# Four-stage token mixer on one core: loads in groups on two queues, the last batch's attention in two groups of heads

## The chip, the cores and the metric

The kernel runs on one core of one Trainium2 chip. The metric is the device time of one launch in microseconds, the median of the timed runs.

## The reference, cut to what matters

The input is x of 8 batches of 512 tokens of 128 numbers. Four layers follow one another; each adds its result to x, and a layer norm closes each.

```python
x = _layernorm(x + L0_attn(x))  # delta rule
#   q, k, v = h @ Wq, h @ Wk, h @ Wv;  k / |k|;  v = ema(v)
#   S = S + b_t (v_t - S k_t) k_t^T;  o_t = S q_t;  then Wo, a gated MLP
x = _layernorm(x + L0_ffn(x))   # per token: 16 heads of 8 attend to each other
#   att = softmax(q . k over the heads of one token);  att @ v;  then 8 mixed experts
x = _layernorm(x + L1_attn(x))  # gated scan: state = g_t * state + k_t v_t^T; q_t state
x = _layernorm(x + L1_ffn(x))   # 8 heads of 16 over the 512 tokens
#   attn = softmax(q k^T * scale);  attn @ v;  four nested projections
```

## The kernel before, in words

The 512 tokens of a batch are 4 tiles of 128. Each engine runs four streams of steps, A to D, one for each layer; each stream takes its 8 batches in turn. The order in which an engine takes the steps of its streams is written out as a string (`PE_ORDER`, `ACT_ORDER`, `DVE_ORDER`, `POOL_ORDER`, `SP_ORDER`; `pipeline`, line 467): a letter is the next step of that stream, up to its `yield`. `S` is a step of the setup. In PE's string `F` is a filler: a product of the identity with itself into a bank that nobody needs (`idle`, line 1673). The strings come from a planner with costs; the engines run them as fixed queues, with semaphores for what is not yet there. PE's string has 905 fillers. Several batches are under way at once: while D works on one batch, C works on the next and A and B on later ones; the last stage D runs alone.

The start. SP issues the load of the first input, then the 12 loads whose names begin with `L0_attn` (`first_loads`, line 521, semaphore `w_first`), then the 35 others (`w_others`). ACT, DVE and PE wait for all of `w_first` before anything else (lines 751, 996, 1358). DVE folds the norms' weights into the matrices. POOL makes the identity, then runs its string, which begins `ASASA`: the reset of stage A's inverse, the masks (`build_masks`, line 551), `rms_rstd` of the first batch (line 589: mean square to its root's reciprocal), `build_others` (line 578, it fills `k_stack`), the key norm (line 625).

Stage A inverts triangular matrices by doubling: DVE copies halves under a mask (`take_half`, line 1068; `inv1` to `inv5`, `invT1` to `invT6` below), PE multiplies, ACT copies. Stage B's attention in one token stands on POOL and DVE: POOL multiplies queries with keys (line 652, 4 instructions a tile) and probabilities with values (line 663), DVE sums (lines 1155, 1175) and multiplies with the reciprocal of the sum of probabilities (line 1181, two inputs from SBUF).

Stage D has 8 heads of 512 x 512 scores. Queries and keys are split in three bf16 parts and stacked over partitions: ACT and POOL make the parts (lines 938 to 951, 714 to 721), SP spills them to DRAM in two DMAs (line 510) and, once both have landed, loads them back in 6 DMAs for the queries and 6 for the keys (line 516). For each head and tile PE multiplies rows of scores (`s_ps`, 32 products with three banks of `psD`), and DVE takes the negative maximum of each (line 1306). When all 32 are there, four DVE instructions split the maxima in three parts (lines 1310 to 1317); PE turns them (8 shifts, line 1631) and ACT copies them into rows of `q_stack` (line 956). So a second set of 32 score products (`scores`, line 1635) comes with the maximum taken off; ACT takes the exponential of each (line 969), and after each four of them PE adds values (`v_aug`, lines 1655 to 1658). Then come two copies `oT`, a division, the projection, the last norm and the store.

## Time and profile before

| what | us |
|---|---|
| median of 3 timed runs | 1133.21 |
| lowest and highest | 1125.42, 1143.19 |
| the profiled execution, its time | 1141.23 |
| its span from the first to the last instruction | 1139.5 |
| PE, DVE, POOL, ACT busy | 1027.8, 758.2, 685.4, 544.6 |

Times in the rows are from the span's start. Busy times of PE overlap somewhat, since products are pipelined and their ends are modelled. An fp32 product is two records, a bf16 product one; a few records of products are missing. `PEclk` is TensorE's granted clock as a share of 2.4 GHz.

### The profile page before, as it was taken

How to read it: one execution, taken by the hardware profiler on the slowest of the kernel's cores; microseconds unless marked ns; L12 is line 12 of the kernel's file. 1: busy time of each engine (PE TensorE's matmuls, PEld its weight loads, DVE VectorE, ACT ScalarE, POOL GpSimd, SP SyncE). 2: the span in 40 equal slices, each digit the busy share in tenths (PEclk: the TensorE clock that was granted, in tenths of full speed). 3: DMA queues.
4: the chain of work that ended last, by engine and by line, in shares of the span. 5: the costliest groups of instructions: out<-in, count | busy, mean ns of one | idle time of the engine just before them, and what ended most of it. 6: DMA issues, size and time to landing. Idle time of an engine off the chain costs nothing.

```text
span 1139.5 us, 19306 instructions
## 1 busy us (share of the span) xinstructions
PE 1027.8 (90%) x7081; PEld 813.8 (71%) x7115; DVE 758.2 (67%) x1700; ACT 544.6 (48%) x1434; POOL 685.4 (60%) x822
## 2 busy tenths in 40 slices
PE   2698789969979998999999998989999999999997
PEld 1596687858756876678667775876778786886874
DVE  2313864884888489865987697859886984871441
ACT  2124135225546535753585367645674347237144
POOL 9204945966489538962798289836983897202100
PEclk9699899989999899989999999999999999999999
DMA  4000000001400140005000400050005000400500
GB/s 81 23 11 1 1 10 1 1 1 38 56 1 2 42 61 1 1 11 93 1 1 36 68 1 1 4 100 1 1 1 93 1 1 29 65 1 1 93 1 10
DMA packets 32334, 26.98 MB, mean 24 GB/s; under 512 B 5040, under 2 KB 30192, under 8 KB 32240
## 3 DMA queue, kind: packets, MB, share of 16 engines
q1 hardware_dynamic: 32240, 25.75, 12.8%
q8 instruction: 56, 0.92, 0.3%
q14 instruction: 38, 0.31, 0.1%
HBM read 17.35 MB, written 8.39 MB: 23 GB/s over the span
## 4 chain that ended last, share of the span: by engine, by line
PE 59%; DVE 16%; POOL 12%; issue 6%; ACT 6%; DVEq 0%; another core or an unknown queue 0%; ACTq 0%; POOLq 0%
PE psA L1346 29%; PE psD L1346 12%; PE psC L1346 9%; PE psB L1346 6%; DVE neg_max L1306 5%; POOL prod L652 3%; DVE acc L1233 1%; DVE bn L1055 1%; DVE space_a L1071 1%; POOL space_c L446 1%; PE psA L1351 1%; POOL space_c L448 1%; ACT x L748 1%; DVE score L1155 1%; PE psC L1351 1%
## 5 line engine op out<-in xcount | busy, mean ns | idle before, releaser
L1346 PE MATMUL psA<-ident 128*128 128x128 f32 x1810 | 260.4, 280 | 0.6 <-DVE space_a L1071 0.3
L1346 PEld LDWEIGHTS psA<-ident 128*128 128x128 f32 x1810 | 245.8, 195 | 19.6 <-issue 5.3
L748 ACT ACTIVATE space_d<-psD 128x512 f32<-128x512 f32 x264 | 145.8, 600 | 60.9 <-PE psD L1346 35.8
L652 POOL TENSOR_TENSOR prod<-qkv 128x512 f32<-128x512 f32 x128 | 163.5, 1304 | 17.8 <-DVE qkv L1146 17.8
L663 POOL TENSOR_TENSOR prod<-score,qkv 128x512 f32<-128x512 f32 x128 | 161.7, 1296 | 8.9 <-ACT score L748 8.9
L1306 DVE TENSOR_REDUCE neg_max<-psD 128x1 f32<-128x512 f32 x256 | 157.4, 678 | 12.7 <-PE psD L1346 12.5
L599 POOL TENSOR_TENSOR var_eps<-mv,eps_ln 128x4 f32<-128x4 f32 x32 | 6.4, 201 | 210.3 <-DVE mv L1060 210.3
L1346 PE MATMUL psC<-space_c 128*128 128x128 f32 x608 | 88.9, 285 | 9.0 <-POOL decay L450 7.1
L1346 PE MATMUL psA<-space_a 128*128 128x128 f32 x576 | 81.0, 290 | 17.0 <-DVE space_a L1071 14.4
L1346 PEld LDWEIGHTS psA<-space_a 128*128 128x128 f32 x576 | 75.0, 202 | 25.6 <-DVE space_a L1071 11.6
L1346 PEld LDWEIGHTS psC<-space_c 128*128 128x128 f32 x608 | 78.5, 195 | 20.7 <-POOL decay L450 13.2
L1346 PE MATMUL psD<-k_stack,q_stack 96*128 96x512 bf16 x256 | 85.5, 383 | 2.5 <-DVE neg_max L1306 2.2
L1155 DVE TENSOR_REDUCE score<-prod 128x128 f32<-128x1024 f32 x64 | 76.5, 1205 | 8.1 <-POOL prod L652 8.0
L1175 DVE TENSOR_REDUCE attn_tok<-prod 128x64 f32<-128x1024 f32 x64 | 76.3, 1205 | 7.7 <-POOL prod L663 7.6
L1346 PE MATMUL psD<-q_stack,k_stack 128*128 128x512 bf16 x222 | 74.7, 385 | 6.8 <-ACT q_stack L748 2.3
L1233 DVE SCALAR_TENSOR_TENSOR acc<-psB,mix,acc 128x128 f32<-128x128 f32 x256 | 70.0, 343 | 6.8 <-PE psB L1346 5.8
L748 ACT ACTIVATE q_stack<-psD 32x512 bf16<-32x512 f32 x64 | 33.7, 582 | 79.1 <-PE psD L1346 78.8
L1346 PE MATMUL psD<-space_d,v_aug 128*32 128x512 f32 x512 | 66.5, 603 | 0.6
L1346 PE MATMUL psB<-experts,hTB 128*128 128x256 f32 x256 | 66.0, 387 | 0.2 <-DVE lg_sub L1210 0.2
L748 ACT ACTIVATE space_a<-psA 128x512 f32<-128x512 f32 (+1 forms) x64 | 37.9, 595 | 57.2 <-PE psA L1346 53.5
L628 POOL TENSOR_TENSOR xx<-x_in,delta 128x512 f32<-128x512 f32 x8 | 10.2, 1275 | 85.2 <-DVE delta L1126 85.2
L1346 PEld LDWEIGHTS psD<-q_stack,k_stack 128*128 128x128 bf16 x256 | 22.0, 98 | 54.4 <-ACT space_d L748 45.1
(272 smaller groups left out, 2116.4 us busy)
## 6 DMA issues: line engine op xcount, KB each, us to landing
parts<-qk_part SPq DMA_DIRECT2D x16, 384.0 KB, 2.3
q_stack<-parts SPq DMA_DIRECT2D x48, 128.0 KB, 4.3
k_stack<-parts SPq DMA_DIRECT2D x48, 128.0 KB, 7.5
x_in<-in_L_attn_x SPq DMA_DIRECT2D x8, 256.0 KB, 3.4
out<-y SPq DMA_DIRECT2D x8, 256.0 KB, 2.4
experts<-in_L_ffn_We SPq DMA_DIRECT2D x1, 512.0 KB, 8.4
w_L_attn_Wq<-in_L_attn_Wq SPq DMA_DIRECT2D x2, 64.0 KB, 2.3
w_L_attn_Wk<-in_L_attn_Wk SPq DMA_DIRECT2D x2, 64.0 KB, 2.2
```

Of the source, the lines that this page charges most:

```text
L446: engine.tensor_tensor(pairs(flat_q, m)[:, :, 1, :], pairs(flat_q, m)[:, :, 1, :], blocks[:, :, 0, :].broadcast_to([P, many, m]), ALU.mult)
L448: engine.tensor_tensor(pairs(flat_k, m)[:, :, 0, :], pairs(flat_k, m)[:, :, 0, :], blocks[:, :, 1, :].broadcast_to([P, many, m]), ALU.mult)
L652: gp.tensor_tensor(prod_qk(j)[:, some], q[:, some], k[:, some], ALU.mult).then_inc(qk_done.sem, 1)
L663: gp.tensor_tensor(prod_pv(j)[:, some], p[:, some], v[:, some], ALU.mult).then_inc(pv_done.sem, 1)
L748: return nc.scalar.activation(out, in_, func, **more)
L1055: last = ve.bn_stats(bn[:, i, j, :], y[:, j, :])
L1155: ve.tensor_reduce(score[:, j % 2, some], prod_qk(j)[:, some], AX.X, ALU.add).then_inc(dve_b.sem, dve_b.inc())
L1175: last = ve.tensor_reduce(attn_tok[:, j, some], prod_pv(j)[:, some], AX.X, ALU.add)
L1233: ve.scalar_tensor_tensor(out=acc[:, j, :], in0=psB[:, n % 2, (2 * i + e) * D:(2 * i + e + 1) * D], scalar=mix[:, j, first + e:first + e + ...
L1306: ve.tensor_reduce(neg_max[:, j, h:h + 1], bank(psD, n % 3), AX.X, ALU.max, negate=True).then_inc(max_done.sem, 1)
L1346: return pe.matmul(out, lhsT, rhs, start=start, stop=stop)
L1351: last = pe.transpose(to[:, j, :], x[:, j, :], ident[:, :])
```

## The change

Loads: SP now loads the first input and 4 of the first weights, ACT at its start 3 more (together `w_first`); the other 5 of `L0_attn` follow on SP with a semaphore of their own, `w_next`. ACT begins with the squares of the first input; the waits for the weights move to the steps that use them. The folding of `w_gate` and `w_up` moves from DVE's start into a setup step of its own, first in DVE's string.

Maxima: in every batch their parts are now made for 4 heads at a time, after 16 and after 32 maxima. In the last batch (`groups_together` false) PE makes 16 row products, 4 shifts and the first 4 scores; the other 16 row products, in two banks of `psB`, alternate with the scores of the first group; then come the other 4 shifts and the scores of the second group.

Key stack: in the last batch the 6 loads of the keys' stack are issued by ACT, after the end of batch 6's exponentials, and no longer by SP after the queries' 6.

All strings but their beginnings are new. PE's has 886 fillers for 905; up to the last batch's first row product 781 for 786, behind it 105 for 119. Between the last projection of stage C (`hv`) and that product they are 59 for 67: 7 before the turn of batch 6's `oT` became 15, 48 right before the row products became 25. PE's first 289 letters, ACT's first 101 and POOL's first 70 are as before, and DVE's first 119 but for the new first letter. In batch 1 DVE's string had `take_half` of `inv4` and `invT4` after the multiply of line 1181 for tile 1, and now has them before it; POOL's had the last step of stage C's decay right before the products of line 652 for tiles 2 and 3, and now has a last product of line 663 between.

```diff
-CHAINED = {"a": 5, "b": 26, "c": 7, "d": 7}
+CHAINED = {"a": 5, "b": 26, "c": 7, "d": 10}
...
 PE_ORDER = (
...
 ACT_ORDER = (
...
 DVE_ORDER = (
...
 POOL_ORDER = (
...
 SP_ORDER = (
...
-        w_first, w_others = sem("w_first"), sem("w_others")
+        w_first, w_next, w_others = sem("w_first"), sem("w_next"), sem("w_others")
...
-        neg_parted = sig("neg_parted")
+        neg_parted = sig("neg_parted", 2)
...
-        first_loads = [n for n in loads if n.startswith("L0_attn")]
+        sp_first = ["L0_attn_Wk", "L0_attn_beta_w", "L0_attn_beta_b", "L0_attn_Wq"]
+        act_first = ["L0_attn_norm1_w", "L0_attn_Wv", "L0_attn_alpha_logit"]
+        next_loads = [n for n in loads if n.startswith("L0_attn") and n not in sp_first + act_first]
...
-        FIRST_LOADED, OTHERS_LOADED = 16 * len(first_loads), 16 * len(other_loads)
+        FIRST_LOADED, NEXT_LOADED = 16 * len(sp_first + act_first), 16 * len(next_loads)
+        OTHERS_LOADED = 16 * len(other_loads)
...
+        def max_bank(b, n):
+            return bank(psD, n % 3) if groups_together(b) or n < 16 else bank(psB, n % 2)
+        def shift_bank(b, h):
+            return bank(psD, h % 3) if groups_together(b) or h < HALF else bank(psB, h % 2)
+        def groups_together(b):
+            return b < B - 1
+        def stacks(b):
+            return (q_stacks[:, b % 2], Q_PARTS), (k_stacks[:, b % 2], K_PARTS)
+        def k_by_act(b):
+            return b == B - 1
         def prod_qk(j):
...
-                for i, (to, parts) in enumerate(((q_stacks[:, b % 2], Q_PARTS), (k_stacks[:, b % 2], K_PARTS))):
+                for i, (to, parts) in enumerate(stacks(b)):
+                    if i and k_by_act(b):
+                        break
...
-            for name in first_loads:
+            for name in sp_first:
...
+            for name in next_loads:
+                sp.dma_start(*loads[name]).then_inc(w_next, 16)
...
             def fire(out, in_, func, **more):
...
+            for name in act_first:
+                act.dma_start(*loads[name]).then_inc(w_first, 16)
...
-            act.wait_ge(w_first, FIRST_LOADED)
-            fire(alpha[:, :], cols["L0_attn_alpha_logit"][:, :], ACT.Tanh, scale=0.5).then_inc(act_ready, 1)
-            act.wait_ge(ready_a, 1)
...
+                if not later(b):
+                    act.wait_ge(w_first, FIRST_LOADED)
+                    fire(alpha[:, :], cols["L0_attn_alpha_logit"][:, :], ACT.Tanh, scale=0.5).then_inc(act_ready, 1)
...
+                if not later(b):
+                    act.wait_ge(ready_a, 1)
...
-                    if i == 0:
+                    if i == 0 or k_by_act(b):
...
+                if k_by_act(b):
+                    act.wait_ge(spilled.sem, spilled.at(b))
+                    act.wait_ge(sT_ps.sem, sT_ps.at(b - 1, 0))
+                    to, parts = stacks(b)[1]
+                    for n, part in enumerate(parts):
+                        act.dma_start(to[n * HD2:(n + 1) * HD2, :, :],
+                                      parts_dram[1, :, part, :].rearrange("(h d) t -> d h t", d=HD2)
+                                      ).then_inc(stacked.sem, 16)
...
             def stream_d(b):
-                for h in range(NH2):
-                    act.wait_ge(maxT_ps.sem, maxT_ps.at(b, h + 1))
-                    fire(q_stacks[STACK:P, b % 2, h, :], psD[STACK:P, h % 3, :], ACT.Copy).then_inc(q_aug.sem, 1)
-                    yield
+                def shifts(heads):
+                    for h in heads:
+                        act.wait_ge(maxT_ps.sem, maxT_ps.at(b, h + 1))
+                        fire(q_stacks[STACK:P, b % 2, h, :], shift_bank(b, h)[STACK:P, :], ACT.Copy
+                             ).then_inc(q_aug.sem, 1)
+                        yield
...
                 def heads_out(a):
...
+                yield from shifts(range(NH2 if groups_together(b) else HALF))
...
+                    if s == NT and not groups_together(b):
+                        yield from shifts(range(HALF, NH2))
+                        heads_out(0)
+                        yield
...
-                    if s == NT:
+                    if s == NT and groups_together(b):
...
-            for name in ("L0_attn_w_gate", "L0_attn_w_up"):
-                fold(name, "L0_attn_norm2_w")
...
             def lay_out_weights():
+                dve.wait_ge(w_next, NEXT_LOADED)
+                for name in ("L0_attn_w_gate", "L0_attn_w_up"):
+                    last = ve.tensor_scalar(mats[name][:, :], mats[name][:, :], cols["L0_attn_norm2_w"][:, :], None,
+                                            ALU.mult)
+                last.then_inc(ready_a, 1)
+                yield
...
-                    ve.tensor_reduce(neg_max[:, j, h:h + 1], bank(psD, n % 3), AX.X, ALU.max,
+                    ve.tensor_reduce(neg_max[:, j, h:h + 1], max_bank(b, n), AX.X, ALU.max,
...
-                dve.wait_ge(max_done.sem, max_done.at(b))
-                ve.tensor_copy(neg_part[:, :, :, 0], neg_max[:, :, :]).then_inc(dve_d.sem, dve_d.inc())
...
+                    if n % 16 < 15:
+                        continue
+                    heads = slice(h + 1 - HALF, h + 1)
+                    dve.wait_ge(max_done.sem, max_done.at(b, n + 1))
+                    ve.tensor_copy(neg_part[:, :, heads, 0], neg_max[:, :, heads]).then_inc(dve_d.sem, dve_d.inc())
...
+                    ve.tensor_tensor(neg_part[:, :, heads, 2], neg_max[:, :, heads], neg_part[:, :, heads, 1],
+                                     ALU.subtract).then_inc(neg_parted.sem, 1)
+                    yield
...
-            pe.wait_ge(w_first, FIRST_LOADED)
-            pe.wait_ge(ready_a, 1)
...
             def turn_weights():
...
+                if not later(b):
+                    pe.wait_ge(w_first, FIRST_LOADED)
+                    pe.wait_ge(ready_a, 1)
...
+                if not later(b):
+                    pe.wait_ge(w_next, NEXT_LOADED)
+                    pe.wait_ge(ready_a, 2)
...
-                for n in range(NH2 * NT):
+                def rows_of_scores(n):
...
-                    if n >= 3:
-                        pe.wait_ge(max_done.sem, max_done.at(b, n - 2))
-                    mm(bank(psD, n % 3), tile_of(q_stack[0:STACK, h, :], j), k_stack[0:STACK, h, :]
+                    banks = 3 if groups_together(b) or n < 16 else 2
+                    if banks == 2 and n < 18:
+                        pe.wait_ge(mixed.sem, mixed.at(b))
+                    elif n >= banks:
+                        pe.wait_ge(max_done.sem, max_done.at(b, n + 1 - banks))
+                    mm(max_bank(b, n), tile_of(q_stack[0:STACK, h, :], j), k_stack[0:STACK, h, :]
...
-                    yield
-                pe.wait_ge(neg_parted.sem, neg_parted.at(b))
-                for h in range(NH2):
-                    if h >= 3:
-                        pe.wait_ge(q_aug.sem, q_aug.at(b, h - 2))
-                    for j in range(NT):
-                        last = mm(psD[STACK:P, h % 3, j * P:(j + 1) * P], neg_part[:, j, h, :], ident_bf[:, :])
-                    last.then_inc(maxT_ps.sem, 1)
-                    yield
+                def shifts(heads):
+                    pe.wait_ge(neg_parted.sem, neg_parted.at(b, 1 + heads[-1] // HALF))
+                    for h in heads:
+                        banks = 3 if groups_together(b) or h < HALF else 2
+                        if h - heads[0] >= banks:
+                            pe.wait_ge(q_aug.sem, q_aug.at(b, h + 1 - banks))
+                        for j in range(NT):
+                            last = mm(shift_bank(b, h)[STACK:P, j * P:(j + 1) * P], neg_part[:, j, h, :],
+                                      ident_bf[:, :])
+                        last.then_inc(maxT_ps.sem, 1)
+                        yield
...
                 def scores(n):
...
-                pe.wait_ge(q_aug.sem, q_aug.at(b))
-                for n in range(HALF):
-                    scores(n)
-                    yield
-                for s in range(2 * NT):
+                def values(s):
...
-                    if s + 1 < 2 * NT:
-                        for i in range(HALF):
-                            scores(HALF * (s + 1) + i)
-                            yield
...
+                together = groups_together(b)
+                for n in range(NH2 * NT if together else 16):
+                    rows_of_scores(n)
+                    yield
+                yield from shifts(range(NH2 if together else HALF))
+                pe.wait_ge(q_aug.sem, q_aug.at(b, NH2 if together else HALF))
+                for n in range(HALF):
+                    scores(n)
+                    yield
+                for s in range(2 * NT):
+                    if not together and s == NT:
+                        yield from shifts(range(HALF, NH2))
+                        pe.wait_ge(q_aug.sem, q_aug.at(b))
+                        for i in range(HALF):
+                            scores(HALF * NT + i)
+                            yield
+                    for i in range(HALF):
+                        if s + 1 < 2 * NT and (together or s + 1 != NT):
+                            scores(HALF * (s + 1) + i)
+                            yield
+                        if not together and s < NT:
+                            rows_of_scores(16 + HALF * s + i)
+                            yield
+                    values(s)
```

## Rows read from the trace of the kernel before

**Rows 1.** Page, parts 1, 4 (by line) and 5

```profile
PE 1027.8 (90%) x7081; PEld 813.8 (71%) x7115; DVE 758.2 (67%) x1700; ACT 544.6 (48%) x1434; POOL 685.4 (60%) x822
...
PE psA L1346 29%; PE psD L1346 12%; PE psC L1346 9%; PE psB L1346 6%; DVE neg_max L1306 5%; POOL prod L652 3%; DVE acc L1233 1%; DVE bn L1055 1%; DVE space_a L1071 1%; POOL space_c L446 1%; PE psA L1351 1%; POOL space_c L448 1%; ACT x L748 1%; DVE score L1155 1%; PE psC L1351 1%
...
L1346 PE MATMUL psA<-ident 128*128 128x128 f32 x1810 | 260.4, 280 | 0.6 <-DVE space_a L1071 0.3
...
L1306 DVE TENSOR_REDUCE neg_max<-psD 128x1 f32<-128x512 f32 x256 | 157.4, 678 | 12.7 <-PE psD L1346 12.5
```

**Rows 2.** Timeline of the start (start, us, engine, line): ACT, POOL, PE

```profile
9.16 1.28 ACT L748 ACT_TABLE_LOAD   x1 [9.16 <-DMA w_down<-in_L_attn_w_down]
...
17.45 1.28 ACT L748 ACTIVATE xsA<-x_in,rstd 128x128 f32<-128x128 f32 x4 [5.10 <-POOL rstd L594]
...
36.29 1.14 ACT L748 ACTIVATE kn<-psA,rstd 128x128 f32<-128x128 f32 x4 [7.94 <-POOL rstd L625]
...
15.90 0.24 POOL L574 TENSOR_SCALAR_AFFINE_SELECT joinT<-joinT 128x64 f32<-128x64 f32 x1
...
18.87 1.09 PE L1351 MATMUL psA<-ident,xsA 128*128 128x128 f32 x4 [18.87 <-ACT xsA L748]
```

**Rows 3.** Timeline of SP's queue; a stretch (last two numbers: DMA share, GB/s)

```profile
1059.82 2.69 SPq L516 DMA_DIRECT2D q_stack<-parts  x6
1062.55 2.80 SPq L516 DMA_DIRECT2D k_stack<-parts  x6
...
1062.00:1072.00 10.00, 10.00 (x88) 9.79 (x87) 1.85 (x12) 1.67 (x5) 1.56 (x4) 1.00 1.14 127
```

**Rows 4.** The stall at 228 us, L1181's durations in ns, another meeting

```profile
228.27 9.88 DVE L1181 TENSOR_TENSOR attn_tok<-attn_tok,prob_rec 128x128 f32<-128x128 f32 x1
...
228.25 9.76 POOL L652 TENSOR_TENSOR prod<-qkv 128x512 f32<-128x512 f32 x8
...
238.54 2.07 PE L1346 MATMUL psA<-space_a 128*128 128x128 f32 x8 [7.91 <-DVE space_a L1071]
...
238.50:243.70 5.20, 5.16 (x24) 5.16 (x25) 3.46 (x6) 0.38 (x1) 0.00 (x0) 0.50 0.01 3
...
L1181 DVE TENSOR_TENSOR attn_tok<-attn_tok,prob_rec x32: 291/698/9876, 128.8 to 957.9; 128x128 f32<-128x128 f32 x32
...
471.12 6.29 POOL L652 TENSOR_TENSOR prod<-qkv 128x512 f32<-128x512 f32 x5
...
472.46 1.33 DVE L1181 TENSOR_TENSOR attn_tok<-attn_tok,prob_rec 128x128 f32<-128x128 f32 x1
```

**Rows 5.** A stretch (us, busy of PE, PEld, DVE, ACT, POOL, PEclk, DMA share, GB/s)

```profile
45.00:800.00 755.00, 686.51 (x4643) 545.64 (x4661) 539.52 (x1176) 367.95 (x1035) 494.02 (x573) 0.96 0.11 21
```

**Rows 6.** Timeline of the last batch's stage D: PE and DVE

```profile
1063.40 10.98 PE L1346 MATMUL psA<-ident 128*128 128x128 f32 x96
1074.22 0.81 PE L1346 MATMUL psD<-k_stack,q_stack 96*128 96x512 bf16 x3
...
1074.64 19.22 DVE L1306 TENSOR_REDUCE neg_max<-psD 128x1 f32<-128x512 f32 x32 [9.10 <-PE psD L1346]
...
1094.69 0.30 DVE L1317 TENSOR_TENSOR neg_part<-neg_max,neg_part 128x32 bf16<-128x32 f32 x1
...
1097.28 0.40 PE L1346 MATMUL psD<-ident_bf,neg_part 128*32 128x128 bf16 x4
...
1098.03 0.40 PE L1346 MATMUL psD<-ident_bf,neg_part 128*32 128x128 bf16 x4
...
1101.28 0.38 PE L1346 MATMUL psD<-q_stack,k_stack 128*128 128x512 bf16 x1
...
1105.17 1.06 PE L1346 MATMUL psD<-space_d,v_aug 128*32 128x512 f32 x8
...
1110.93 1.06 PE L1346 MATMUL psD<-space_d,v_aug 128*32 128x512 f32 x8
...
1122.89 1.92 PE L1346 MATMUL psD<-space_d,v_aug 128*32 128x512 f32 x16
```

More of the change, by code:

```diff
@@ new lines @@
+    "DAADCDCDDADCDAFCADADAAADAFAAAAAAAFFAFFFFFACBFFFFCFBAFFCFAFFFFFCFABFFABFBFFFFFFFBBAFBABBABBAFFFDDDFFF"
+    "FFFFFDFFCDDFDFDFFDCDDFDFCDDDFFDFCDDDBCFABDADDDCDADCDDADDDBCDDBCBDDDCDDDDDCDDDDDDCDDADCDADDDCDADCDDDA"
+    "CDDACDDAADDDDAAFFFDFDDDADDADAFADACDAFFCFDFACAAFFFCFAAABABAAAFFAFAFBAFABABABBFFBDDDBBDABADBADDDDDCACD"
+    "DDFFCFDFDCDDFDFFDFCFFFFFFDFDFFDBCDDADBCDDACDDDADBDACBBDDDDCDDDDCDDDDCDDDDCADCDADCDDCDDACDDDADDDDADAD"
+    "ADDADDADDADDDADAADACAFFFFFFFCFDFACAAFFCFAAABABAAAFFAFAFBAFABABABBFFBDDDBBADBABDADACDDDFCFFFDCDDFDFFD"
@@ L72 @@
+    "FFCDDDFFCDDFFFFCFFDFFFFFCDDFDFFFFFCDDFDFFFFCDDFFDFFFCDFDFDFFFFCFFFFFFFFCDDDFFDFCDDDFCDFFFFDDCDDFFCDD"
+    "FFFDFDDDFFFDFDFFFFFDDFFFDFDDDFFFDFDDFFFCFFFFFFFCFDFDFFFFCFDDCFFDFDFFDDFDFFDFDFDFFFFFFFFFFFFFFFDFFFFF"
+    "DFFFFDFFFFFFFFFFFFFFFFFFFFFFFFFDDDFFDFFDFDFFDFDFFDFDFFDFDFFDFDFFDFDFFFFFFFFFFFDDDFFDFFFFFDDFFFDFDFFD"
+    "DDDFDFDDDDDDDFDFDDDDDDDFDFDDDDDFFFDFFDFFFFFFFDDFFFDFDFFFFDDFFFDFDFFDFDFFDFDDDFFFDFDDDFFFDFDFDFFFFFFF"
+    "DFFFFFDFFFFD"
 )
@@ new lines @@
+    "AAADAAACCBACBCCABACBABAAAABACBCACBCABAAAAADDDDDDDDBDDDDDDADDADBDADDDCDADDDDCDDADDDDCDDADDBDDDDABDCCD"
+    "ACCCADCAABABAABABABAAAAAABCCCACBABABAAAAADDDDDDDDDDBDDDDADDADCDDADBDCDDADDDDDDDACDDDDADDBDDDDDABCCAD"
+    "CCCADCAABABAABABABAAAAAABCCACBCABBAAAAAAAAAADDDBDDDDDADDDDBCDDADDDCDADDDCDDADBDDDDDDADDBCCDAACDDAACC"
+    "DDABDCDADBADBABABDAAADABACBCBCBCBBCDDDCDDDDDDDBDDCDDDBDDDDDDDDDDDDDDDDBDCCBDCBDCCBDDCBDDDDDDBDCCCCDD"
+    "DDCDDDDDDCDDDDDDDDCDDDDDDDDDCCDDCDDCCDDDDCDDDDDCDDDDDDDDDDDDDDDDDDDDDDDDDDDDDDDDDDDDDDDDDDDDDDD"
@@ L93 @@
+    "BBBABBBDBBDBABDADDDADDDDDDDDDDDCDDDCBDDCDDDDCDDDDBDDAACDABBBDCBABCBABCBCBABABBCABABCAABBBBCAABBBABAB"
+    "BBABACABADABBBBDBBABBABBDBADDDDDDDDDDDDDDDDBBCBBBCDDBCBDDCBDDDCDBDBCBBDDCBDDDDCBDCBDCBBBCBBBBBBBBBCB"
+    "BCBBBBBBBBDBBBDDDDDDDDDDDDDDDCDDCDDCDDDCDDDCDDDCDDDCDDDCDCCCCCDDDDDDDDDDDDDDDDDDDDDDDDDDDDDDDDDDDDDD"
 )
 POOL_ORDER = (
[L95 to L96 removed]
@@ L100 @@
+    "BBBBBCBBBBBDBBCDCBBCCCABACABBACBBBCBCBCBBCABCBCBBCBBBBBBBBBBCBBBBBCBBBBBBCDCCCDBBABCACABABCBBCBBACBC"
+    "BCBCBCBBBBBBBBBBCBBBBBBBBCBBBBBBCDCCCDBBABCAACBBABCBBCBBACBCBBCBCBCBBBBBBBBBBCBBBBBBCBBBBBBCCCCBBADD"
+    "BACBBCBBBBBCBCBBCBCBBCBBCBCBBBBBBBBBBCBBBBBBBBCBBCCCCBDCDCCCCCCDDD"
 )
 SP_ORDER = (
-    "LLLKOKLOKLKOLOKLKOKOKOO"
+    "LLLKLOKOKLOKLOKLKOKOKOO"
 )
```

76 lines of the change are left out of this document (26 added, 50 removed).

## The prediction, made before the change was run

> **What bounds the kernel now.** I read the page first: the busy shares, then the chain that ended last by line. PE is busy for 1027.8 of the 1139.5 us of the profiled execution, and its products are the first four lines of the chain, 29, 12, 9 and 6%; the first line of another engine is DVE's maxima with 5% [rows 1]. One group is the largest: 1810 records of the identity product, 260.4 us [rows 1]. They are the 905 fillers of the PE order, two records each. A run of 48 of them took 10.98 us, so one costs 0.229 us [rows 6]. A filler is an instruction in a fixed queue: it runs whether it is needed or not. So PE works through a plan written beforehand; time is lost where a real wait is longer than planned, and a stall can hardly be caught up. Where the plan holds, a changed plan is worth the fillers and waits that it drops. Then I read the timeline at the start, at PE's longest idle time, and in the last stage D. The execution took 1141.23 us for its span of 1139.5; the three timed runs have the median 1133.21 (1125.42 to 1143.19), so it stands 8 us above it. I sum on the profiled execution and carry the difference to the median.
>
> **The start: 0.** The change makes seven loads, not twelve, the condition for the first products, and lets ACT square the first input without waiting for the last of them. Before, ACT begins at 9.16 on the landing of `w_down`, and after the squares it idles 5.10 us until 17.45 for POOL's `rstd` [rows 2]. POOL is the late one: its last mask instruction ends at 16.14 [rows 2], and `rms_rstd` stands behind it. The POOL order starts `ASASA` in both kernels, so the masks stay ahead of that step, and PE's first transpose stays at 18.87. The next wait is POOL's again: ACT scales the keys at 36.29 after 7.94 us of idle time for the key norm, which stands behind `build_others` [rows 2]. An earlier load lengthens ACT's idle time and nothing else. The folding of gate and up becomes a DVE step ahead of the key floor and the scan, which wait for PE's keys (behind 18.87); the five loads it needs follow four others on SP. Should the first function now be Square and the table be loaded a second time for Tanh, that costs 1.28 us [rows 2], under the same cover. Bounds: 0 to +1.3. The other weights' loads move up by three issues, and PE's step on them stands in the idle time before the keys.
>
> **The key stack by ACT's queue: 0.** For the last batch SP issues six q parts from 1059.82 in 2.69 us and six k parts from 1062.55 in 2.80 us; issuing ends at 1065.35 [rows 3]. From 1062 to 1072 the 16 DMA engines show a busy share of 1.14 at 127 GB/s, and go on so after the last issue [rows 3]. The first row product, which waits for the stacks, starts at 1074.22 [rows 6]. So the transfer sets the landing. Two bounds: 0, and -2.7 us, the issue time of one half. I take 0, also because PE's order bars the gain: from the last projection of stage C to the first row product the new order has 59 fillers for 67 (8 x 0.229 = 1.8 less), and five more score products (5 x 0.22) with one more value step (1.0), 2.1 more. What is queued behind ACT's new wait for the spill and its six issues (2.8 us) is the end of batch 6: its last `oT`, `o_T` and output. The order spends 15 fillers (3.4 us) where 7 stood for that. If the spill is later than planned, batch 6 ends late, and 25 fillers (5.7 us) are left before the row products: that cover is used up only by over 5 us. The Trainium skill ("DMA: Bandwidth & Descriptors", Issuing engines are not separate DMA queues) speaks against this edit too: it says that DMAs started from several engines run on the same 16 DMA engines, so that more issuers save only issue time. By it this term is 0 to -2.7; a doubled rate would have given about -6, half of the 12 us. The row agrees with the rule.
>
> **Stage D of the last batch: -4.5.** Before, 32 row maxima run for 19.22 us (0.60 each) from 1074.64; four instructions split them in parts until 1094.99; eight shifts follow, 0.75 apart (1097.28 to 1098.03), and the first score product of the second kind stands near 1101.06 (its record is missing; the one at 1101.28 is the second) [rows 6]. Now 16 maxima and four shifts come first: 16 x 0.60 = 9.6 and 4 x 0.75 = 3.0 less, so the first score stands 12.6 earlier, at 1088.4. Then the second half is put back in. (a) In three rounds of four scores, four row products of 0.22 (three in 0.81, with the last one's own 0.38) take the place of two of the four fillers: 4 x 0.22 - 2 x 0.23 = 0.42 a round, 1.3 in all. A round took 2.88 (1105.17 to 1110.93, two) [rows 6], and DVE's 0.60 a maximum fits in. (b) Before, 11.0 us pass from the third value step's end (1111.9) to the seventh (1122.89) [rows 6]. Now come four row products and five fillers (2.0), a value step (1.0), seven fillers (1.6), four shifts with their eight fillers (3.1), 7.7 in all, and then a fresh start, which before took from 1101.06 to the first value step at 1105.17, and two rounds: 4.1 + 6.0 = 10.1. That is 17.8 for 11.0, 6.8 more. -12.6 + 1.3 + 6.8 = -4.5. The rest, from there to the store, is unchanged. Bounds: the 14 fillers dropped in this stage alone, 14 x 0.229 = -3.2; and 9.6 less the second split of 1.1, if nothing else were put back, -8.5.
>
> **Everything before it: -1.1 and +2.5.** Ahead of the last stage D the order has 781 fillers for 786: 5 x 0.229 = -1.1. In all batches the parts of the maxima are now made in two halves. The four took 1.1 us (the end of the maxima, 1093.86, to 1094.99) [rows 6], and half the columns save little of it, so each of the first seven batches has one chain more. It stands on the path only where DVE's maxima do: the chain has 5% of the span on that line, some 55 us, out of 157.4 busy [rows 1]: one third. 7 x 1.1 / 3 = +2.5; bounds 0 and +7.7. Behind that step in DVE's queue stand the mask copies of stages A and C, for which PE waits.
>
> **The stall at 228 us: -10.5.** This is the largest loss. A DVE multiply (L1181, 32 in all, median 0.70 us) began at 228.27 and took 9.88, as long as POOL's eight unbroken products of 9.76 from 228.25 [rows 4]. Queued behind it stood the copy that PE awaited: PE idled 7.91, and its clock fell to 1.2 GHz, 0.50 from 238.5 to 243.7 [rows 4]; 5.2 us at half speed are 2.6 lost. Price 7.9 + 2.6 = 10.5. The order is changed just there: stage A's two copies (`inv4`, `invT4`) now stand before that multiply on DVE, no longer behind it, and POOL's decay step stands before the last value product, not right before the run of eight. So the two no longer begin within 0.02 us of each other. Most of the 32 got through sooner, as the median says; the one at 472.46 came 1.3 us into a run of POOL's products that went on to 477.41, and was done in 1.33 [rows 4]. I take -10.5; the other bound is 0.
>
> **The sum.** -4.5 - 1.1 + 2.5 - 10.5 + 0 + 0 = -13.6: the profiled execution's 1141.23 would be 1127.6, and the median 1133.21 becomes 1119.6, say 1120.0. Whether the stall is in the median runs no row shows; that is in the range.
>
> **The rivals.**
> 1. The stall stays once, or was not in the median runs: -3.1, 1130. For it: POOL's eight products of the second half again run unbroken. Against: where they met differently, as at 472.46, it was over in 1.33.
> 2. Slower: DVE's multiply starves more often. Counting in POOL's orders, the products for tiles 2 and 3 run unbroken in batches 0, 1 and 3 before, and in 0, 1, 2, 3 and 7 now. One in three starved. It decides from the second starved run: +10.5 on -3.1, +7.4, 1141. Against: a start within 0.02 us is rare. The Trainium skill ("GPSIMD Engine Reference", Key points) says that GpSimd shares its SBUF interfaces with VectorE, with contention for VectorE instructions of two SBUF inputs. L1181 is one; by that rule every unbroken run can hold it, which is this rival.
> 3. The new order also meets its waits better in the middle. From 45 to 800 us the granted clock is 0.96 [rows 5]: 0.04 x 755 = 30 us lost at most. If it wins back half of it: 1105. Against: the order's totals of fillers are nearly the same.
> 4. The start does what the words say: up to ACT's idle 5.1, 1115. Against: POOL's rows.
>
> **How the numbers follow.** Forecast 0.52 (own range 1112 to 1128), rival 1 0.25, rival 2 0.07, rival 3 0.12, rival 4 0.04. From 1105 to 1140 some 2 in 10 are left out. Two per cent, about what a measurement tells from no change, is 22.7 us: under 1110.5 I put most of rival 3 and a tail of the forecast, 0.16; over 1155.9 0.03; the rest 0.81.
>
> **What would show it.** Right: PE's first transpose still near 18.9 behind `rstd`; no L1181 near 10 us; first scores 14 us after the last batch's first row product where 27 passed, and two sets of maxima; 62 us from that product to the end become 58. Stacks still landing some 14 us after the spill. Wrong: a first transpose well before 16; L1181 or another DVE instruction held for a whole POOL run; PE idle before the row products; more low clock in the middle.

## The result, and the profile after

| what | before | after |
|---|---|---|
| median of 20 timed runs each, us | 1136.13 | 1128.13 |
| lowest and highest | 1125.42, 1150.12 | 1124.45, 1132.87 |
| profiled execution and its span | 1141.23, 1139.5 | 1127.93, 1126.2 |

The ratio of the compared runs is 0.9958 with an interval of 0.9941 to 0.9975: 4.8 us less (2.8 to 6.7), by the measure of 2% no change. The comparison leaves out executions that lie over 1.5% above the fastest of the same kernel, six of before and none of after, which is why it is smaller than the 8.0 us between the medians and the 9.0 us between the means of all twenty (1137.4 and 1128.3). Forecast were 13 us less, 1120. The two profiled executions do lie 13.3 us apart, and 13.6 was the sum: so the question is why the median did not follow.

The page of the kernel after, the rows that answer to [rows 1] (parts 1, 4 and 5):

```profile
PE 1022.0 (91%) x7077; PEld 805.2 (72%) x7077; DVE 762.5 (68%) x1732; ACT 544.7 (48%) x1434; POOL 686.2 (61%) x822
...
L1397 PE MATMUL psA<-ident 128*128 128x128 f32 x1772 | 252.9, 280 | 0.3 <-DVE space_a L1119 0.3
```

PE still carries the kernel; the 38 records fewer are the 19 fillers that the new order lacks.

The timeline of the start after, ACT, POOL and PE, against [rows 2]:

```profile
4.12 1.28 ACT L773 ACT_TABLE_LOAD   x1 [4.12 <-DMA x_in<-in_L_attn_x]
...
17.45 1.28 ACT L773 ACTIVATE xsA<-x_in,rstd 128x128 f32<-128x128 f32 x4 [10.66 <-POOL rstd L619]
...
36.29 1.14 ACT L773 ACTIVATE kn<-psA,rstd 128x128 f32<-128x128 f32 x4 [7.72 <-POOL rstd L650]
...
15.90 0.24 POOL L599 TENSOR_SCALAR_AFFINE_SELECT joinT<-joinT 128x64 f32<-128x64 f32 x1
...
18.87 1.08 PE L1402 MATMUL psA<-ident,xsA 128*128 128x128 f32 x4 [18.87 <-ACT xsA L773]
```

The table load ahead of the squares begins 5.0 us earlier, and ACT's idle time behind them grows from 5.10 to 10.66: both waits end with POOL's root, to the hundredth where they ended before.

The place of the stall after (timeline of DVE and POOL; durations of L1229, the multiply that was L1181), against [rows 4]:

```profile
230.16 1.31 DVE L1229 TENSOR_TENSOR attn_tok<-attn_tok,prob_rec 128x128 f32<-128x128 f32 x1
...
228.84 4.98 POOL L677 TENSOR_TENSOR prod<-qkv 128x512 f32<-128x512 f32 x4
...
L1229 DVE TENSOR_TENSOR attn_tok<-attn_tok,prob_rec x32: 291/816/1415, 129.2 to 943.1; 128x128 f32<-128x128 f32 x32
```

The multiply meets POOL's products here too, and none of the 32 takes over 1.42 us.

The last batch after (SP's and ACT's queues, PE, DVE), against [rows 3, 6]:

```profile
1050.06 2.70 SPq L539 DMA_DIRECT2D q_stack<-parts  x6
1050.06 2.78 ACTq L986 DMA_DIRECT2D k_stack<-parts  x6
...
1065.19 0.81 PE L1397 MATMUL psD<-k_stack,q_stack 96*128 96x512 bf16 x3 [0.37 <-issue]
...
1079.26 0.59 PE L1397 MATMUL psD<-q_stack,k_stack 128*128 128x512 bf16 x2
...
1083.79 1.07 PE L1397 MATMUL psD<-space_d,v_aug 128*32 128x512 f32 x8
...
1087.10 1.06 PE L1397 MATMUL psD<-space_d,v_aug 128*32 128x512 f32 x8
...
1109.59 1.92 PE L1397 MATMUL psD<-space_d,v_aug 128*32 128x512 f32 x16
```

First scores come 14.1 us after the first row product, a round of four scores and its values takes 3.31, and the last but one value step comes 44.40 after the first row product where it was 48.67 [rows 6]: 4.3 less. From the first stack load to that product it is 15.13 us, for 14.40 before [rows 3, 6].

### The profile page after: what moved, and what is told of

Same layout as the page of the kernel before. It is cut to its first block, busy times and chain, and to the rows that moved or that the text cites. A ratio compares the mean times of both kernels' runs of the same rounds, so it can differ in the third digit from the quotient of the medians.

```text
span 1126.2 us, 19303 instructions
## 1 busy us (share of the span) xinstructions
PE 1022.0 (91%) x7077; PEld 805.2 (72%) x7077; DVE 762.5 (68%) x1732; ACT 544.7 (48%) x1434; POOL 686.2 (61%) x822
## 4 chain that ended last, share of the span: by engine, by line
PE 61%; POOL 14%; DVE 13%; issue 6%; ACT 4%; DMA 1%; SPq 0%; DVEq 0%; ACTq 0%; POOLq 0%
PE psA L1397 30%; PE psD L1397 12%; PE psC L1397 9%; PE psB L1397 6%; POOL prod L677 4%; DVE neg_max L1354 3%; DVE bn L1103 1%; DVE space_a L1119 1%; POOL prod L688 1%; POOL space_c L449 1%; POOL space_c L451 1%; DVE score L1203 1%; PE psD L1402 1%; PE psA L1402 1%; POOL rstd L650 1%
## 5 line engine op out<-in xcount | busy, mean ns | idle before, releaser
L1397 PEld LDWEIGHTS psA<-ident 128*128 128x128 f32 x1772 | 237.9, 194 | 21.8 <-issue 8.3
L1397 PE MATMUL psA<-ident 128*128 128x128 f32 x1772 | 252.9, 280 | 0.3 <-DVE space_a L1119 0.3
L688 POOL TENSOR_TENSOR prod<-score,qkv 128x512 f32<-128x512 f32 x128 | 164.5, 1315 | 1.3 <-ACT score L773 1.3
L1354 DVE TENSOR_REDUCE neg_max<-psD 128x1 f32<-128x512 f32 x240 | 149.0, 679 | 8.8 <-PE psD L1397 8.2
L1397 PE MATMUL psD<-q_stack,k_stack 128*128 128x512 bf16 x256 | 86.9, 383 | 3.0 <-ACT space_d L773 2.3
L1397 PE MATMUL psD<-k_stack,q_stack 96*128 96x512 bf16 x240 | 79.2, 386 | 3.3 <-DVE neg_max L1354 2.7
L773 ACT ACTIVATE q_stack<-psD 32x512 bf16<-32x512 f32 x60 | 31.3, 580 | 70.4 <-PE psD L1397 70.1
L773 ACT ACTIVATE join_p<-psA 128x256 f32<-128x256 f32 x48 | 18.6, 387 | 80.2 <-PE psA L1397 80.0
```

What stands on the lines that cost most here:

```text
L688: gp.tensor_tensor(prod_pv(j)[:, some], p[:, some], v[:, some], ALU.mult).then_inc(pv_done.sem, 1)
L773: return nc.scalar.activation(out, in_, func, **more)
L1354: ve.tensor_reduce(neg_max[:, j, h:h + 1], max_bank(b, n), AX.X, ALU.max, negate=True).then_inc(max_done.sem, 1)
L1397: return pe.matmul(out, lhsT, rhs, start=start, stop=stop)
```

## The experiments

**The kernel before, profiled eight times more.** The first forecast term to be tested was the largest, the stall. There is no edit. The first four:

> The kernel before, profiled once more. Theory (the stall at 228 us is in some executions only): an execution of about 1130 us or less shows the multiply of L1181 at 1.3 us or less throughout, PE without the idle time of 7.9 us near 231, and a span shorter than 1139.5 by about 10. Rival (the stall is in every execution, and PE catches up later): an execution near 1130 us shows a multiply near 9.9 us as well.

> The kernel before, profiled again. Theory (a held multiply comes at some place in one execution of three or so): an execution over 1137 us shows a DVE multiply of over 5 us with PE idle for over 5 us behind it, one of 1122 to 1133 shows none. Rival (the clock alone spreads the times): executions over 1137 without such a multiply.

> As for the execution before this one: over 1137 us with a held multiply, 1122 to 1133 without; rival: over 1137 without one.

> As for the two executions before this one: over 1137 us with a held multiply, 1122 to 1133 without; rival: over 1137 without one.

None of these fell among the longer runs, so four more followed, with a sharper measure:

> The kernel before, profiled again. Span times granted clock gives the time at full speed; the profiled execution with the held multiply has 1139.5 x 0.965 = 1099.6, five without one have 1091.5 to 1095.8. Theory (the held multiply separates the two groups of runs of before, 1090 to 1096 and 1098 to 1101): an execution with a product of 1097 or more shows a DVE instruction held for over 5 us and PE idle behind it, one below 1097 shows none. Rival: a product of 1097 or more without one.

> The same: product of span and clock 1097 or more with a held DVE instruction of over 5 us, below 1097 without; rival: 1097 or more without one.

> The same: product of span and clock 1097 or more with a held DVE instruction of over 5 us, below 1097 without; rival: 1097 or more without one.

> The same: product of span and clock 1097 or more with a held DVE instruction of over 5 us, below 1097 without; rival: 1097 or more without one.

All nine profiles of the kernel before, the one of the forecast first, ordered by the multiply of tile 1 in batch 1:

| execution | us | clock | span x clock | the multiply, us | PE idle behind it |
|---|---|---|---|---|---|
| first | 1141.23 | 0.965 | 1099.6 | 9.88 | 7.91 |
| again6 | 1136.64 | 0.969 | 1099.7 | 9.88 | 7.92 |
| again7 | 1144.55 | 0.963 | 1100.5 | 9.87 | 7.91 |
| again8 | 1132.82 | 0.973 | 1100.6 | 9.88 | 7.91 |
| again | 1127.95 | 0.973 | 1095.8 | 1.38 | none |
| again2 | 1123.21 | 0.975 | 1093.5 | 1.39 | none |
| again3 | 1130.52 | 0.969 | 1093.8 | 1.38 | none |
| again4 | 1122.85 | 0.975 | 1093.1 | 1.38 | none |
| again5 | 1133.75 | 0.968 | 1095.8 | 1.38 | none |

The timeline of two of them at that place. Execution again8, DVE, POOL and PE:

```profile
228.29 9.88 DVE L1181 TENSOR_TENSOR attn_tok<-attn_tok,prob_rec 128x128 f32<-128x128 f32 x1
...
228.28 9.74 POOL L652 TENSOR_TENSOR prod<-qkv 128x512 f32<-128x512 f32 x8
...
238.56 1.22 PE L1346 MATMUL psA<-space_a 128*128 128x128 f32 x4 [7.91 <-DVE space_a L1071]
```

Execution again2:

```profile
228.08 1.39 DVE L1181 TENSOR_TENSOR attn_tok<-attn_tok,prob_rec 128x128 f32<-128x128 f32 x1
...
228.05 10.10 POOL L652 TENSOR_TENSOR prod<-qkv 128x512 f32<-128x512 f32 x8
...
230.27 1.06 PE L1346 MATMUL psA<-space_a 128*128 128x128 f32 x8
```

It is one program at one place. In the one, the multiply waits for all eight of POOL's products, in the other for the first only. Four of nine held: their mean is 1138.8 us, that of the five others 1127.7, 11.1 less; the stall was priced at 10.5. At the place itself the price is sharper: from the start of the multiply of tile 0 in this batch to that of tile 2 the four take 34.8 to 35.4 us and each of the five 24.7, so 10.4 more; from there to the end the two kinds need 878.4 and 878.0 us on average, so nothing of it is caught up. Span times clock parts the two kinds of these nine without exception, held ones at 1099.6 to 1100.6, the others at 1093.1 to 1095.8. The rival, a product over 1097 without a hold, did not occur. The other expectation, by time alone (over 1137 held, below 1133 not), missed once: again8 had a hold at 1132.82, since its clock was high elsewhere. By the product, 14 of 29 timed runs of before lie over 1097 (1097.9 to 1105.8), and of after's 20 none (1087.9 to 1092.3). In another set of 17 runs of before it is 9, but there the product leaves no gap (1096.9, then 1097.9); and the two sides differ by 6.7 us in the 29 (1131.6 and 1138.3) and by 4.8 in the 17, less than the profiles show. So about half of before's executions seem to have a hold; for the timed runs that is inferred from the product, which sorts them less cleanly, for the nine it is seen.

The hold has an earlier sign. 6.3 us ahead of it, the multiply of tile 0 meets three short POOL instructions of stage C's decay. Execution again8, DVE and POOL, then again2:

```profile
221.99 1.27 DVE L1181 TENSOR_TENSOR attn_tok<-attn_tok,prob_rec 128x128 f32<-128x128 f32 x1
...
221.86 0.63 POOL L446 TENSOR_TENSOR space_c<-space_c,decay 128x256 f32<-128x256 f32 x1
222.44 0.62 POOL L448 TENSOR_TENSOR space_c<-space_c,decay 128x256 f32<-128x256 f32 x1
```

```profile
221.85 0.61 DVE L1181 TENSOR_TENSOR attn_tok<-attn_tok,prob_rec 128x128 f32<-128x128 f32 x1
...
221.70 0.62 POOL L446 TENSOR_TENSOR space_c<-space_c,decay 128x256 f32<-128x256 f32 x1
222.28 0.67 POOL L448 TENSOR_TENSOR space_c<-space_c,decay 128x256 f32<-128x256 f32 x1
```

In the four held executions this multiply already waits for two POOL instructions (1.25 to 1.27 us), in the five others for one (0.61 or 0.62). So in this kernel the meetings of one execution are not independent chances: something that differs between the two kinds is there before the hold begins. What it is, no row shows.

**The order turned round in the kernel before.**

```diff
 DVE, batch 1 of stage B and batch 2 of stage A
-... B1.multiply of tile 1, A2.inv4, A2.invT4, C0.state ...
+... A2.inv4, A2.invT4, B1.multiply of tile 1, C0.state ...
```

> The kernel before with three steps of DVE's order in batch 1 turned round: the two masked copies inv4 and invT4 now ahead of the multiply for tile 1. Theory (the stall is in some executions only, and is what spreads the times of before from 1125 to 1150): the runs lie close together, within some 8 us and none over 1135, and against the fast runs of before the ratio is 0.996 to 1.000. Rival 1 (the stall is in nearly all runs of before): 10.5 us less, ratio near 0.991. Rival 2 (the spread of before has other causes): runs as far apart as those of before, ratio 1.00.

> The turned order in the kernel before, profiled again; its runs spread over 1123 to 1147 us as before's do, and their products of span and clock over 1091 to 1106. Theory (a hold at another of the contacts takes the place of the one removed): an execution with a product of 1097 or more has a DVE instruction held for over 5 us at another place, one below 1097 none. Rival (without the hold in batch 1 the spread comes from elsewhere): 1097 or more without any.

> The same: a product of span and clock of 1097 or more with a DVE instruction held for over 5 us at another place than the multiply of tile 1 in batch 1; rival: without any.

Measured: 1136.18 us in 12 runs from 1122.70 to 1146.92, ratio 1.0033 (0.9991 to 1.0074). The theory as it stood there fell: the runs are as far apart as before's, and 8 of the 12 products lie over 1097. The first profile has no hold (1131.67 us), the third none either (1122.66 us, product 1091.8). The second, 1139.1 us with a product of 1099.9, has one (DVE and PE):

```profile
233.52 8.29 DVE L1181 TENSOR_TENSOR attn_tok<-attn_tok,prob_rec 128x128 f32<-128x128 f32 x1
241.73 0.28 DVE L1272 COPY space_c<-psC 128x128 f32<-128x128 f32 x1
...
242.83 0.79 PE L1346 MATMUL psC<-g_attnT,space_c 128*128 128x128 f32 x2 [7.21 <-DVE space_c L1275]
```

It is the same multiply, against the same run of eight products, not at another place as expected. Only what stands behind it is now stage C's copy, and PE waits 7.21 us for that. Whatever is queued behind a held instruction becomes the victim; moving PE's copies out of its shadow saved nothing. The earlier sign holds here too: the multiply of tile 0 took 1.25 us in the held profile, 0.62 and 0.64 in the two others.

**The multiply moved to POOL, in both kernels.**

```diff
-                    dve.wait_ge(pv_used.sem, pv_used.at(b, j + 1))
-                    ve.tensor_tensor(attn_tok[:, j], attn_tok[:, j], prob_rec..., ALU.mult).then_inc(attn_done.sem, 1)
...
+                def divided(j):
+                    pool.wait_ge(pv_used.sem, pv_used.at(b, j + 1))
+                    gp.tensor_tensor(attn_tok[:, j], attn_tok[:, j], prob_rec..., ALU.mult).then_inc(attn_done.sem, 1)
```

> The kernel before with the multiply of L1181 moved from DVE to POOL (tiles 0 and 1 ahead of the probability products of tile 2, tiles 2 and 3 behind those of tile 3), so that no DVE multiply of two SBUF inputs stands beside POOL's unbroken products at that place. Theory (the wide spread of before, 1122 to 1150, comes from this multiply being held for a whole POOL run in some executions): the runs lie within some 8 us, none more than 8 over the fastest, no PE idle time of 5 us or more in the profile; POOL's 32 multiplies of some 0.35 us and their later start cost up to 4 us. Rival (the spread comes from elsewhere, the clock for instance): runs as far apart as those of before, over 20 us.

> The same move of the multiply to POOL in the kernel after. Theory: after had no held multiply in its profile, so the profile is within 3 us of it, about 1126 to 1131, and the runs lie within 8 us. Rival (after loses time to its 14 short contacts of some 0.5 us each): up to 5 us faster, 1123.

Measured in before: 1147.94 us, six runs within 6.5 us (1144.28 to 1150.82), ratio 1.0150 (1.0113 to 1.0187); in after 1149.37 us (1143.14 to 1153.89), ratio 1.0156. The spread of before did shrink, from 21 us (1122.28 to 1143.50 in the same set), and no PE idle time of 5 us was left behind the start, which agrees with the theory. In after the expectation, 1126 to 1131 us with runs within 8 us, missed on both counts; the runs lie 10.8 us apart. The cost of up to 4 us was far off in both: POOL's queue has the multiply in order, and waits for DVE's sums (view of the waits, kernel before with this edit):

```profile
POOL attn_tok L669 <- DVE attn_tok L1188: 25.5, 8, 5.7
```

25.5 us of waits and 32 instructions of 0.41 each. With a loss of that size the spread is weak evidence; the nine profiles carry the point.

**The meeting of the two engines by itself.** Behind the last step of the kernel after, 60 times:

```diff
+                ve.tensor_copy(acc[:, 2, 0:8], psum...).then_inc(go, 1)      # POOL starts 8 products on go
+                ve.tensor_copy(score..., psum[0:n]); ve.tensor_copy(x3..., psum[0:n])   # n = 8, 24, ... 472
+                ve.tensor_tensor(acc[:, 0], attn_tok[:, 0], prob_rec..., ALU.mult)      # or tensor_scalar, one input
```

> The kernel after with a measurement behind its last step: 60 times POOL runs eight products without a break, as in stage B, and DVE, started at the same moment, copies a growing number of PSUM columns and then does one instruction: 30 times the multiply of two SBUF inputs of 128x128, 30 times a scaling of one SBUF input of 128x128. So the start moves over the first POOL product and into the next. Theory (a hold for a whole run is a matter of chance at any contact, rare): nearly all of the 30 multiplies end with the POOL product in which they began, within 1.4 us, and at most a few take the rest of the run, 5 us or more. Rival 1 (it is the place: a start within 0.1 us of a POOL product's start is always held): every multiply that starts there takes over 5 us. Rival 2 (a hold needs more than these two engines): none over 1.5 us. The scaling of one input: within 0.5 us if only two SBUF inputs are affected.

Measured (timeline of DVE and POOL; then each form's least, median and longest, ns):

```profile
1141.18 1.38 DVE L1414 TENSOR_TENSOR acc<-attn_tok,prob_rec 128x128 f32<-128x128 f32 x1
...
1141.16 9.78 POOL L777 TENSOR_TENSOR prod<-qkv 128x512 f32<-128x512 f32 x8 [0.28 <-DVE acc L1410]
...
L1414 DVE TENSOR_TENSOR acc<-attn_tok,prob_rec x30: 283/908/1383, 1129.3 to 1423.9; 128x128 f32<-128x128 f32 x30
...
L1418 DVE TENSOR_SCALAR acc<-x_in x30: 217/840/1319, 1433.0 to 1724.5; 128x128 f32<-128x128 f32 x30
```

58 of the 60 started inside the first product, 0.02 to 0.95 us behind its start, and each ended some 0.1 us after it: the later the start, the shorter, 1.38 down to 0.46 and 1.32 down to 0.40. None was held for a second product. That excludes rival 1 (the first start, 0.02 us behind, was not held), and fits rival 2, that a hold for the whole run needs more than these two engines; with 29 meetings in one execution, a rare chance or another kind of execution is not excluded, and no start fell into a later product of a run. The scaling was expected within 0.5 us and waited as well. The Trainium skill ("SBUF — State Buffer", SBUF: two separate sides) says that VectorE and GpSimd share a pair of ports under an exclusive lock, kept for one whole instruction, for VectorE instructions of two SBUF inputs or in a mode that uses both ports. The 58 agree. If each instruction takes the lock anew, a wait could end with one POOL instruction, 1.4 us here; the holds of 8.3 to 9.9 us went on to the end of the run, and the measurement decides.

**The last stage D as it was, in the kernel after.**

```diff
-            return b < B - 1
+            return b < B          # groups_together: the last batch too; PE's order behind it from before
```

> The kernel after with the last batch's stage D as it was before (all 32 maxima, then 8 shifts, then all scores; PE's order from the first row product on is that of before, 119 fillers for 105). Theory (the step of -4.5 us holds; from the first row product to the sixth value step 44.4 us passed after, 48.7 before): 4.3 us slower than the kernel after, about 1132.4, ratio to before near 1.000; first scores 27 us behind the first row product. Rival (the overlap is paid back elsewhere): no more than 1 us from the kernel after.

Measured: 1136.49 us (1132.98 to 1144.28), ratio 1.0055 (1.0021 to 1.0089). First row product at 1071.88, last but one value step at 1120.75: 48.87 us against 44.40, so 4.5 of the difference are this stage, as expected. The median lies 4 us over the expected 1132.4, in part as holds came back: by the product, 4 of its 12 runs are at 1097 or more, and its profile has one, in batch 4. The eight others have the median 1134.6; what makes the rest of the 4 us is not shown. The hold (DVE, then PE):

```profile
572.64 8.62 DVE L1229 TENSOR_TENSOR attn_tok<-attn_tok,prob_rec 128x128 f32<-128x128 f32 x1
...
582.61 1.62 PE L1415 MATMUL psA<-space_a 128*128 128x128 f32 x6 [7.08 <-DVE space_a L1119]
```

Up to the last batch this kernel has after's order. So that order is not proof against holds either; they were only rarer in the runs of after.

**The parts made once in the first seven batches, in the kernel after.**

```diff
+                    if b < B - 1:                       # no parts after 16 maxima, four instructions of 8 heads after 32
```

> The kernel after with the parts of the maxima made once per batch in the first seven batches, the last batch as it is. Theory (the step of +2.5 us): 2.5 us faster than the kernel after, about 1125.6; bounds of that step 0 and 7.7 us. Rival (the second chain of four stands beside other work): within 0.7 us of the kernel after. A rival for the whole: if the chains cost near 7 us, they alone explain why the change gained 4.8 us and not 13.6, about 1121.

Measured: 1129.41 us, ratio to before 0.9961 (0.9931 to 0.9992), where after has 0.9958. Added up, from first start to last end, the 14 chains of after's first seven batches take 26.7 us and the 7 whole ones 17.4, so a second chain adds 1.3 us of DVE's time per batch, and none of it shows in the total, as the rival had it. One of the 12 runs, 1138.18 us, has a product of 1096.6 where the others have 1089.6 to 1093.6; it may have a hold.

**The key stack back on SP, in the kernel after** (`k_by_act` false, and one step of ACT's order less).

> The kernel after with the key stack's six loads of the last batch back on SP behind the queries' six. Theory (the step of 0 us: the transfer, and PE's order, set the first row product, not the issuing): the first row product still about 15 us after the first stack load is issued, total within 1 us of the kernel after, about 1128. Rival (two queues save issue time): PE waits up to 2.8 us more ahead of the first row product, total up to 2.8 us longer. Second rival (two queues double the rate): 6 us longer.

Measured: 1128.99 us. On SP (its queue, then PE):

```profile
1051.73 2.69 SPq L539 DMA_DIRECT2D q_stack<-parts  x6
1054.45 2.80 SPq L539 DMA_DIRECT2D k_stack<-parts  x6
...
1066.44 0.81 PE L1397 MATMUL psD<-k_stack,q_stack 96*128 96x512 bf16 x3
```

14.71 us from the first load to the first row product, with no wait in front of it, for 15.13 with two queues. The total stays within 1 us of after's, so both rivals are out: the loads' packets end before the 25 fillers do, with either queue (in after at 1064.1 for 1064.8).

**POOL's start turned round, in the kernel after.**

```diff
-POOL: reset, masks, rms_rstd, build_others, key norm, ...
+POOL: reset, four memsets, rms_rstd, masks, key norm, build_others (k_stack in pieces), ...
-DVE, PE: layout of the weights (lay, turn) ahead of the inverse
+DVE, PE: the same steps between its levels 3 and 6
```

> The kernel after with POOL's start turned round: the first reciprocal root right after four memsets and ahead of the masks, the key norm ahead of the other memsets, those of k_stack in 16 pieces; DVE's layout of the weights and PE's two steps on them moved behind it. Theory (the step of 0 us at the start: POOL is what is late, not the loads): PE's first transpose near 9.5 us and not 18.87, the keys scaled near 20 and not 36.29, total 9 to 16 us shorter than the kernel after, 1112 to 1119. Rival (given back later): POOL's memsets now stand beside DVE's first masked copies and hold them, or the order's fixed products eat the lead; total within 3 us of the kernel after.

Measured: 1115.63 us (1112.92 to 1117.28), ratio to before 0.9862 (0.9829 to 0.9895); 12.5 us less than after's 1128.13. PE's string has 880 fillers in it for 886, which at 0.229 each are 1.4 of the 12.5. The timeline of its start:

```profile
7.15 1.02 POOL L626 TENSOR_TENSOR rstd<-ms_eps,minus_half 128x4 f32<-128x4 f32 x1
17.39 1.02 POOL L657 TENSOR_TENSOR rstd<-k_ms,minus_half 128x4 f32<-128x4 f32 x1
...
19.08 1.14 ACT L780 ACTIVATE kn<-psA,rstd 128x128 f32<-128x128 f32 x4
...
9.63 1.09 PE L1409 MATMUL psA<-ident,xsA 128*128 128x128 f32 x4 [9.63 <-ACT xsA L780]
```

PE's first transpose moved from 18.87 to 9.63, the keys from 36.29 to 19.08, and the lead lasted. It beats both kernels.

## Why the prediction was wrong, step by step

**The step that failed is the stall: "I take -10.5".** Its price was right (10.4 at the place, 11.1 between the two kinds of execution). But the term was summed on one execution that contained the hold, and the whole sum was then carried to the median. Only four of nine profiles of before have it; weighted so, it is worth 11.1 x 4/9 = 5.0 us. The reason given, that the turned order parts the two starts, does not hold up: in the nine profiles all starts lie 0.015 to 0.034 us behind that of POOL's product, the held ones at 0.026 or less and the others at 0.026 or more, but holds also came 0.09 and 0.42 us behind the product in which they began, and a start 0.02 behind was not held in the measurement by itself. Rival 1 had said it, "was not in the median runs", at 1130 and 0.25.

**The start: 0.** Right, and for the reason given: POOL, not the loads. a_start shows that the idle time was real gain for the edit that moves POOL's step.

**The key stack: 0.** Right. The wait for PE's order, which the text named second, is what bars the gain.

**The last stage D: -4.5.** Measured -4.3, with a round of 3.31 for the 3.30 worked out. The "62 us from that product to the end" were misread: by the rows they are 65.3, and became 61.0. The stretch before it gave 0.7 back: 15.13 for 14.40 us.

**The extra chains: +2.5.** Wrong in size: about 0. Taking them out gained nothing.

**The fillers ahead: -1.1.** No gain is seen; a loss is likely, but not clear of the spread. Up to the last projection (the copy into `v_aug` ends at 1044.8 in after) the five profiles of before without a hold need 1036.4 to 1047.3, mean 1041.2: after is 3.6 later, where +1.4 was forecast with the chains, and inside their range. The order's totals hide where fillers went. Stretches of after, the fillers from 225 to 300 us, and the same of before (execution again2); columns of the first lines as in [rows 5]:

```profile
237.00:248.00 11.00, 8.30 (x45) 7.92 (x45) 8.01 (x22) 3.41 (x10) 10.84 (x12) 0.69 0.00 0
248.00:300.00 52.00, 48.20 (x281) 36.14 (x280) 34.48 (x92) 29.39 (x95) 30.98 (x40) 0.93 0.29 51
300.00:345.00 45.00, 43.63 (x333) 35.73 (x334) 42.70 (x73) 19.59 (x43) 32.21 (x39) 1.00 0.00 1
225.00:400.00 175.00, 164.36 (x1129) 131.28 (x1129) 133.10 (x300) 91.97 (x249) 127.62 (x149) 0.96 0.17 31
...
L1397 PE MATMUL psA<-ident 128*128 128x128 f32 x114 | 16.7, 295 | 0.0
...
239.09 0.49 PE L1397 MATMUL psA<-v_neg,space_a 128*128 128x128 f32 x2 [1.65 <-DVE space_a L1119]
```

```profile
237.00:248.00 11.00, 9.27 (x76) 8.54 (x75) 10.05 (x24) 4.69 (x14) 10.84 (x12) 1.00 0.00 0
248.00:300.00 52.00, 50.88 (x328) 40.52 (x327) 33.67 (x92) 29.83 (x96) 28.72 (x39) 1.00 0.30 52
300.00:345.00 45.00, 40.53 (x260) 28.39 (x258) 40.20 (x65) 20.34 (x44) 39.27 (x45) 0.89 0.00 1
225.00:400.00 175.00, 164.46 (x1130) 132.14 (x1130) 130.65 (x301) 88.90 (x243) 122.53 (x143) 0.96 0.19 33
...
L1346 PE MATMUL psA<-ident 128*128 128x128 f32 x178 | 23.5, 276 | 0.0
```

Between 225 and 300 us after has 32 fillers fewer, and the granted clock there is 0.69 and 0.93 for 1.00, means of its two levels (1.0 is 2.4 GHz, 0.5 is 1.2); ahead of the fall PE idles 1.65 us from 237.44 for a copy of DVE, with no filler in front. At (1 - clock) x length that is 11 x 0.31 + 52 x 0.07 = 7.0 us at full speed, about what 32 fillers cost (7.3). The two other kernels with this order that had no hold show 0.93 and 0.91 over the 75 us, before's five 0.98 to 1.00. That the missing fillers let the clock fall there is argued from these rows; putting them back was not tried. But it is no lasting loss: before's clock falls a little later, 0.89 from 300 to 345 us in again2 for 1.00 in after, and over 225 to 400 us it is 0.96 in after and 0.96 to 0.98 in before's five.

A steady difference stands at the end. From the last multiply that forms the weights of the experts (`mix`, batch 7) to the end of that copy into `v_aug` the five need 81.2 to 81.9 us, and after, a_whole and a_ksp 83.7 each. PE has 133 fillers there for 126 (7 x 0.229 = 1.6) and one value step more (1.0), work which the new order has moved ahead of the copy. That is 2.3 of the 3.6; the other 1.3 is within the spread. Rival 3, a better middle, did not come.

**Put together.** The mean of before by its two kinds is 1127.7 x 5/9 + 1138.8 x 4/9 = 1132.6, and after is at 1128.1: 4.5 less, 4.8 were measured. That the two agree so well is partly luck, as the means of all twenty runs lie 9.0 apart, and before's share of holds in those runs is not known. By the profiles nearly all the gain is the hold, which after shows in none of its 20 runs by the product; what the last stage saves (4.3, less the 0.7) is about what the middle loses (3.6, with the spread named above). What stays open: what turns a wait for one product into one for eight, what sets the two kinds of execution apart before it, why it is rarer in after, and how much of the gain in the timed runs is something else.

## What to carry to other kernels

A stall in one profile is a term of the median only as often as it occurs: profile the same kernel several times before it is priced, and look whether the timed runs fall into groups (span times granted clock parted the nine profiles, the time did not). A DVE instruction that shares SBUF with long unbroken POOL runs should have nothing urgent queued behind it, on any stream. Before loads are reordered, see which engine ends the wait: here a turned POOL queue, with six fillers less, was worth 12.5 us and the loads nothing.

## What the hardware showed that was not expected

A DVE scaling of one SBUF input, 128x128 in fp32, waited for POOL's product just as the multiply of two did: 1.32 us against 0.22 when it began just ahead of it. A POOL memset held DVE too, in after and in before's nine profiles alike (3.9 to 4.3 us): in after the key floor, which takes 0.37 us in a_start, lasts from 23.85 to 28.00 beside a memset that ends at 27.98.

```profile
23.85 4.15 DVE L1126 TENSOR_SCALAR k_ms<-ms 128x4 f32<-128x4 f32 x1 [15.20 <-ACT xsA L773]
...
21.06 6.92 POOL L608 MEMSET k_stack<- 32x8192 bf16 x1
```

The same multiply at the same place, begun 0.015 to 0.034 us behind the same POOL product, took 1.38 us in five executions and 9.88 in four, and those four could be told 6.3 us earlier by the multiply before it, 1.26 us for 0.61.
